# One core, perceiver layer with 32 experts: gating ahead of the next clip, and an eleventh split down product

## What was changed

VectorE does `gate_h(n)` before `clip(n + 2)` in each step. Eleven pairs instead of ten have split down weights, so `FIRST` is 5 instead of 6. ScalarE makes the high parts of the down weights up to two steps earlier. Pool makes the low parts of the first four down weights one by one after the gate/up low parts of pairs 12 to 15 (counted from 0), instead of after all of them, and the other seven at the end.

```diff
-LAST = 10
+LAST = 11
+BETWEEN = 12
 FIRST = PAIRS - LAST
...
+            def dn_low(i):
+                pool.wait_ge(dn_hi_ready, i + 1)
+                at = (FIRST + i) * 2 * D
+                nc.gpsimd.tensor_tensor(dn_parts(i)[:, 1], dn_w[:, at:at + 2 * D], dn_parts(i)[:, 0], ALU.subtract
+                                        ).then_inc(dn_lo_ready, 1)
+
             for p in range(WHOLE, PAIRS):
                 for c in range(DC):
                     if (p, c) == (WHOLE + 4, 1):
                         inverse_sqrt(2)
                     gu_low(p, c)
-            for i in range(LAST):
-                pool.wait_ge(dn_hi_ready, i + 1)
-                at = (FIRST + i) * 2 * D
-                nc.gpsimd.tensor_tensor(dn_parts(i)[:, 1], dn_w[:, at:at + 2 * D], dn_parts(i)[:, 0], ALU.subtract
-                                        ).then_inc(dn_lo_ready, 1)
+                if p >= BETWEEN:
+                    dn_low(p - BETWEEN)
+            for i in range(PAIRS - BETWEEN, LAST):
+                dn_low(i)
...
                 hT_unit(n)
-                if 0 <= n - 4 < UNITS:
-                    dn_high(n - 4)
+                if 0 <= n - 2 < UNITS:
+                    dn_high(n - 2)
                 for i in range(UNITS, LAST):
-                    if dn_from(i) + 1 == n + 3:
+                    if dn_from(i) + 1 == n + 4:
                         dn_high(i)
...
             for n in range(2, PAIRS + 1):
+                gate_h(n)
                 if n + 2 <= PAIRS:
                     clip(n + 2)
-                gate_h(n)
                 if n - 2 > FIRST:
                     hT_low(n - 2)
```

## What the kernel has to compute

```python
def _clamped_swiglu(x, wg, wu, wd):
    g = jnp.clip(x @ wg.T, -ALPHA, ALPHA)
    u = jnp.clip(x @ wu.T, -ALPHA, ALPHA)
    return jax.nn.silu(g) * u @ wd.T
...
def body(acc, xs):
    wg, wu, wd, p = xs
    return (acc + p[:, None] * _clamped_swiglu(flat, wg, wu, wd), None)
out, _ = jax.lax.scan(body, jnp.zeros_like(flat), (gate_w, up_w, down_w, probs.T))
out = out + _clamped_swiglu(flat, shared_gate_w, shared_up_w, shared_down_w)
```

## The kernel as it stood

| what | value |
|---|---|
| time, median of 3 runs | 73.13 us (72.88 to 73.47) |
| the profiled execution, its time / its span | 73.51 us / 71.7 us |
| TensorE (PE) busy | 66.4 us, 93% of the span |
| VectorE (DVE) busy | 46.4 us, 65% |
| ScalarE (ACT) busy | 45.6 us, 64% |
| Pool busy | 52.9 us, 74% |
| chain that ended last | PE 70%, DVE 19%, ACT 3%, issue 2%, POOL 1% |

### Its profile

The page is one execution under the profiler, slowest core; times in us unless marked ns, Lnnn a source line. Parts: engine busy times, 40 slices in busy tenths (PEclk is TensorE's granted clock), DMA queues, the critical chain, the costliest instruction groups (busy, mean ns, idle before and its releaser), DMA issues.

```text
span 71.7 us, 1577 instructions
## 1 busy us (share of the span) xinstructions
PE 66.4 (93%) x546; PEld 49.4 (69%) x546; DVE 46.4 (65%) x131; ACT 45.6 (64%) x99; POOL 52.9 (74%) x58
## 2 busy tenths in 40 slices
PE   5999997999999999999997999999999999999920
PEld 2347565798864495657775888888888888878910
DVE  0058587684787536798999937635855876698240
ACT  0604556389588656979779999885766974174300
POOL 7311000749999798999896999999999999998000
PEclk9999999999999999999999999999999999999999
DMA  0699999999999999999999995000000000000002
GB/s 0 221 262 287 321 417 418 290 363 412 417 408 406 393 405 333 398 388 381 377 389 397 392 394 204 29 0 0 9 0 0 0 0 0 0 0 0 0 0 73
DMA packets 6342, 15.74 MB, mean 220 GB/s; under 512 B 704, under 2 KB 1472, under 8 KB 6336
## 3 DMA queue, kind: packets, MB, share of 16 engines
q1 hardware_dynamic: 6048, 15.39, 58.6%
q10 hardware_dynamic: 288, 0.27, 1.1%
HBM read 15.52 MB, written 0.13 MB: 218 GB/s over the span
## 4 chain that ended last, share of the span: by engine, by line
PE 70%; DVE 19%; ACT 3%; issue 2%; POOL 1%; DVEq 0%
PE bP L574 16%; PE bY L596 7%; PE bE L437 6%; PE bY L607 6%; PE bXT L586 5%; DVE gu_clip L946 5%; PE bP L374 4%; PE bE L574 4%; PE bY L609 3%; PE bY L426 3%; PE bXT L430 3%; PE bP L401 2%; DVE shifted L842 2%; DVE h L1000 2%; DVE row_max L840 2%
## 5 line engine op out<-in xcount | busy, mean ns | idle before, releaser
L347 POOL TENSOR_TENSOR gu_w<-gu_raw,gu_w 128x512 fp32r<-128x512 f32 x28 | 35.0, 1282 | 1.5 <-ACT gu_w L685 1.3
L574 PE MATMUL bP<-gu_w,xnT_parts 128*128 128x512 f32 x66 | 18.8, 420 | 0.0
L946 DVE TENSOR_SCALAR gu_clip<-bP,clip_at 128x512 f32<-128x512 f32 x13 | 10.4, 805 | 6.4 <-PE bP L574 6.4
L574 PEld LDWEIGHTS bP<-gu_w,xnT_parts 128*128 128x128 f32 x66 | 12.2, 189 | 2.9 <-issue 0.5
L685 ACT ACTIVATE gu_w<-gu_raw 128x1024 fp32r<-128x1024 f32 x10 | 10.5, 1051 | 1.1 <-DMA gu_raw<-moe_w_dram 1.1
L358 POOL TENSOR_TENSOR gu_w<-dn_w,gu_w 128x512 fp32r<-128x512 f32 x7 | 8.8, 1300 | 0.0
L781 ACT ACTIVATE hT_parts<-bXT 128x256 fp32r<-128x256 f32 x10 | 3.8, 384 | 7.3 <-PE bXT L586 7.3
L1000 DVE SCALAR_TENSOR_TENSOR h<-gu_clip,gate,bP 128x128 f32<-128x128 f32 x26 | 7.7, 338 | 0.0
L586 PE MATMUL bXT<-consts_sb,h 128*128 128x128 f32 x33 | 6.3, 274 | 0.5 <-DVE h L1000 0.5
L336 POOL TENSOR_TENSOR aw_sb<-aw_sb,lora_v 128x256 f32<-128x256 f32 x2 | 1.4, 727 | 7.0 <-DMA aw_sb<-attn_w_dram 7.0
L586 PEld LDWEIGHTS bXT<-consts_sb,h 128*128 128x128 f32 x33 | 4.4, 140 | 2.9 <-DVE h L1000 0.9
(11 more groups left out here) (162 smaller groups left out, 124.8 us busy)
## 6 DMA issues: line engine op xcount, KB each, us to landing
gu_raw<-moe_w_dram SPq DMA_DIRECT2D x16, 512.0 KB, 9.7
dn_w<-moe_w_dram SPq DMA_DIRECT2D x16, 256.0 KB, 8.7
aw_sb<-attn_w_dram SPq DMA_DIRECT2D x2, 512.0 KB, 8.3
shared_sb<-shared_w_dram SPq DMA_DIRECT2D x1, 384.0 KB, 15.2
small_sb<-small_dram SPq DMA_DIRECT2D x1, 370.0 KB, 8.2
xwq_sb<-x_wq_dram SPq DMA_DIRECT2D x1, 256.0 KB, 3.8
lora_sb<-lora_dram SPq DMA_DIRECT2D x1, 256.0 KB, 5.6
ctx_sb<-ctx_kv_dram ACTq DMA_DIRECT2D x1, 192.0 KB, 3.5
```

The source lines that it names most:

```text
L347: nc.gpsimd.tensor_tensor(gu_w[:, gu_slot(p), 1, cols], gu_raw[:, raw_slot(p), cols], gu_w[:, gu_slot(p), 0, cols], ALU.subtract).then_inc ...
L574: last = nc.tensor.matmul(bGU[n % 5][:, 0:GU], xnT_parts[:, a, k, :], gu_w[:, gu_slot(n - 1), w, k * GU:(k + 1) * GU], start=(k == 0 and a ...
L946: nc.vector.tensor_scalar(gu_clip[:, n % 4, 0:width], bank[:, 0:width * 2 * I], clip_at[:, 0:1], clip_at[:, 1:2], ALU.min, ALU.max).then_i ...
```

## Forecast, written ahead of the run

TensorE sets the pace where the change acts and would gain 0.64 us (0.50 + 0.14), but the last down product then waits for Pool, leaving 0.57: 73.13 - 0.57 = 72.56 us, range 72.2 to 73.0.

## On the chip

Faster: a run takes 1.2% less time than it did.

The kernel after takes 72.59 us (median of 22 runs), the kernel before 73.26 us beside it (22 runs). The ratio is 0.9881, 95% interval 0.9854 to 0.9907: 0.68 to 1.07 us less. The ratio compares only the fast executions of both kernels (14 of the 22 after), while the medians hold the slow ones too, and so lie closer together, 0.67 us apart. The prediction was 72.56 us, 0.57 less than the 73.13 that it started from.

What follows compares the result with a forecast made beforehand.

Steps and rivals of the forecast that it cites:

- The wait ahead of the transposes of pair 2: TensorE's transposes at 38.22 stand 0.50 us for h; with gating before the clip of pair 4, the 0.50 goes.
- One more split product: TensorE's down product: a plain one takes 0.86 us, a split one 0.72, so 0.14 goes.
- TensorE's own path: TensorE up to the last addition: shortens by 0.64 us, so the addition could start at 68.12 instead of 68.76.
- The order of Pool's parts: Pool's low parts of down weights: their order takes nothing off; the eleventh adds 1.25 us.
- Pool sets the end: Last down product waits for Pool's last low part at 67.22; the addition starts at about 68.19, 0.57 us less.
- The other side: Earlier parts make a gate/up product late, or Pool's parts slow to 1.35 over its last 23: about 74.2 us.
- the outcome that it gave 0.58: Whole kernel: time within 1% of the kernel before, chance 0.58.

## Afterwards

### Why the prediction was right, and where its terms were not

The main cause of the outcome is the gating ahead of the next clip: with that edit alone the stretch from the router's first activation to the last addition fell from 40.05 to 39.38 us, by 0.67, and the time to 0.9904 (0.9857 to 0.9951) of before. The whole change keeps only 0.37 of it there, because Pool's last low parts come late, and gets 0.35 from the end barrier, in which the engines wait for each other as the program closes, for a reason that the prediction did not have. The sum, 0.72 us, agrees with the measured ratio 0.9881 (0.9854 to 0.9907). The parts don't simply add: with all of the change but the new order the sum is already 0.52 us, of which 0.39 lies in the end.

- **The wait ahead of the transposes of pair 2 (forecast 0.50).** Right, and somewhat under-sized. These transposes start 0.66 us earlier in both profiles of the kernel after, and as much with the new order alone. The timeline had shown 0.50 as the wait of the matmul, and 0.93 as that of its weight load; what the chain gained lies between them. The 0.50 is counted from the end of the gate/up matmuls at 36.08 + 1.65 = 37.73, and the profile models such ends: in the kernel after the same matmuls are listed to 41.39 + 1.65 = 43.04, and the transposes start 0.16 us before that, at 42.88.
- **One more split product (forecast 0.14).** Right: a step with it takes 2.33 us instead of 2.49. All parts of the change without the new order shortened the stretch by 0.13.
- **TensorE's own path (forecast 0.64, those two terms).** Too small. Up to its last transposes TensorE gained 1.04 us: 0.66 at pair 2, 0.16 in the split product, 0.15 at a second wait for the gating, ahead of the transposes of pair 14 (from those of pair 13 it is 1.08 us in all three kernels with the old order, 0.92 to 0.93 in all with the new), and 0.07 in small steps. The prediction knew of one wait only.
- **The order of Pool's parts (forecast: takes nothing off).** True of Pool's end. But with the gating moved alone and Pool's order as before, the first split product came late: that step took 2.49 us, where with the interleaved parts it takes 2.33.
- **Pool sets the end (forecast: its last part at 67.22, 0.57 gained).** The mechanism was right, and Pool's end too: 72.58 us in the profile of the kernel after, which reached the router 5.32 us later than that of before, so 67.26 on the scale of before. The term that was mis-sized is the way from there to the last addition, put at 0.05 + 0.87 + 0.05 = 0.97 us: it took 73.71 - 72.58 = 1.13. The last product takes 0.98 when TensorE has stood for Pool first, against 0.87 behind other products, and the hand-over to the addition took 0.10 instead of 0.05. With the 0.04 of Pool's end the stretch shrank by 0.37 instead of 0.57. Of TensorE's 1.04 us Pool so hides 0.67, by two waits: with its last part left out the stretch is 39.24 us, 0.44 less than the 39.68 of the whole change, and the second-last product then still waits 0.23 us for the part before it. The prediction had Pool hide 0.07 of 0.64.
- **What was missing.** The sum ended at the last addition, as if all behind it were constant. It is 2.94 us before and 2.59 after. One more Pool instruction, a memset of an unused tile in the kernel before, gave the same 0.35 alone (ratio 0.9952, interval 0.991 to 0.9994); one less in the kernel after took it away again (2.90). So 0.35 of the 0.72 us is owed to the length of Pool's program and not to the eleventh part's work.
- **The other side (a late gate/up product, or slower Pool parts) did not happen.** Pool's 23 parts from its last idle time on took 28.77 us, 1.25 each as before, and the steps of TensorE after the wait kept their 2.49 and 2.33 us. The prediction put parts of 1.35 instead of 1.25 at 1.7 us; over 23 parts they would be 2.3.

So the number, 72.56 against 72.59, is nearer than its terms deserve, and part of that is luck. Against the traces, the forecast of 0.57 holds 0.20 too much in the stretch and lacks the 0.35 of the end, and the two cancel in part. And by the ratio the gain is 0.87 us (0.68 to 1.07), clearly more than the 0.57 forecast; the medians of all 22 executions of each kernel stand closer, 0.67 us apart. By the ratio the kernel is faster by over 1%, which the prediction gave 0.36, though the interval also reaches into the outcome that it gave 0.58.

Why the length of Pool's program moves the end barrier stays open. The runs show that one instruction moves it, and that an instruction packet of the second DMA queue that carries such packets (q14) goes with it: inside the span in the four profiles with the short end, and not in the four with the long one. In the kernel before it comes only between 72.0 and 72.5 us, after the gap from 71.1 to 71.6 and not in it. The Trainium skill, page "Runtime: NRT & Kernel Launch", section "Instruction fetch mechanics", says that each sequencer refills its instruction memory in blocks through a DMA queue of its own, and calls the cost of a block's border mostly hidden. The traces agree in so far as they list such packets on queues of their own; that the stalls are such borders is not shown. If they are, the cost is not hidden here: 0.35 us at the end barrier, and perhaps 0.27 us in the router.

### What to carry to other kernels

Where one in-order engine serves two stages, put first the operation whose consumer is the pacing engine and already waits: it gave 0.67 us for one line moved. Before moving work onto an engine, add its whole queue from its last idle time to its last result and set it against when that result is wanted; here Pool came 0.6 us late for the last product, and its last part alone cost 0.44 us. And when a change alters the number of an engine's instructions, compare the end barrier and the unexplained gaps of the two traces before the gain is put down to the change: an instruction that did no work was worth 0.35 us.

### What the hardware showed that I had not expected

- The end barrier depends on the length of Pool's program: Pool's two semaphore instructions are 0.4 to 0.5 us apart in the four kernels with the shorter program and 0.1 apart in the four profiles with one instruction more, whether that is a low part of 1.25 us or a memset of 128x1.
- A similar stall can lie inside a chain: with one more memset at VectorE's start, 0.27 us stood between two operations of the router that are 0.02 apart in the kernel after. One profile shows it.
- Six fp32r matmuls of 128x256 took 0.85 to 0.87 us behind other products and 0.96 to 0.98 us after a wait. From the start of their first weight load it is 0.96 to 0.99 us either way: behind other products that load starts 0.11 to 0.12 us ahead of the first matmul, and after the wait both start together.
